# A selective scan on one core: B and C spread by transfers, another order of the projections, and dt*u made by GpSimd

### What is the reference?

```python
xn = layernorm(x, g, b) * (1 + scale) + shift
x_in, z = split(xn @ in_proj_w.T)                 # 1024 channels each
u = silu(causal_conv4(x_in) + conv_b)
dt_r, B, C = split(u @ x_proj_w.T, [64, 80])      # B and C: 16 rows each
dt = softplus(dt_r @ dt_proj_w.T + dt_proj_b)
h[t] = h[t-1] * exp(dt[t] * A) + (dt[t] * u[t]) * B[t]     # per channel and state
y[t] = sum_n h[t, :, n] * C[t, n]
y = (y + u * D_param) * silu(z)
x = x + gate * (y @ out_proj_w.T)
```

### What does the change do?

- The rows B and C leave the PSUM bank once, as 32 rows in SBUF, are written to a buffer in HBM, and are read back on all 128 partitions by eight transfers, one for each group of states (2 rows of B and 2 of C, 1 MB on chip). `pick`, its matmuls and all the copies go. The columns of `x_proj_w` are put in that order ahead of the launch.
- dt*u is made by GpSimd into SBUF and copied by ScalarE into the PSUM bank that the drive reads.
- The projections stand at other steps; the first six parts of the output projection of a chunk are done in its last six steps, and the other ten in the first steps of the next chunk, or after the loop for the last one.

```diff
-        OUT0, Z0, TR, IN0, XP, DT0, BC0 = 2, 18, 34, 37, 55, 58, 59
-        DT_AT, READ, SOFT_AT, ADD_AT = 2, 2, 5, 5
-        STATS, RSTD, NORM = 25, 26, 28
-        OUT_READ = [OUT0 + 4 * t + 6 for t in range(TT)]
-        Z_COPY = [Z0 + 2 * e + 4 for e in range(CT)]
-        Z_SILU = {Z_COPY[2] + 1: (0, 1, 2), Z_COPY[5] + 1: (3, 4, 5), Z_COPY[7] + 1: (6, 7)}
-        TAP = [IN0 + 2 * e + 4 for e in range(CT)]
+        BACK_EARLY = {58 + n: (n // 3, n % 3) for n in range(6)}
+        BACK_LATE = {3: (0, 3), 4: (1, 3)} | {5 + n: (2 + n // 4, n % 4) for n in range(8)}
+        Z_AT = {13 + n: divmod(n, 2) for n in range(2 * CT)}
+        TR = 29
+        IN_AT = {32 + n + n // 3: divmod(n, 2) for n in range(2 * CT)}
+        XP_AT = {54 + n: n for n in range(4)}
+        DT0 = 59
+        DT_AT, READ, SOFT_AT, ADD_AT = 2, 2, 5, 4
+        STATS, RSTD, NORM = 22, 23, 26
+        OUT_READ = [6, 7, 11, 15]
+        Z_COPY = [14 + 2 * e + 3 for e in range(CT)]
+        Z_SILU = {22: (0, 1, 2), 28: (3, 4, 5), 38: (6, 7)}
+        TAP = [i + 3 for i, (e, half) in IN_AT.items() if half]
         U_SILU = {TAP[2] + 3: (0, 1, 2), TAP[5] + 3: (3, 4, 5), TAP[7] + 3: (6, 7)}
-        GATE = {29: 0, 31: 1, 33: 2, 36: 3, 44: 4, 52: 5, 60: 6}
+        GATE = {24: 0, 25: 1, 28: 2, 35: 3, 43: 4, 51: 5, 59: 6}
         GATE_LAST = 2
...
-        bc_parts = r.sb("bc_parts", [2 * BC_ROWS, CH], F32R)
-        bc = r.sb("bc", [P, BC_ROWS, CH])
+        bc_rows = r.sb("bc_rows", [BC_ROWS, CH])
+        bc = r.sb("bc", [P, NG, 2 * G, CH])
...
-            return ([("tr", n, k) for k in range(KD)] + [("in", n, e) for e in range(CT)] + [("xp", n, 0)]
-                    + [("bc", n, q) for q in range(BC_ROWS)])
+            return [("tr", n, k) for k in range(KD)] + [("in", n, e) for e in range(CT)] + [("xp", n, 0)]
         order, weights = before_scan(0), [("in", 0), ("z", 0)]
         for it in range(NCH):
-            order += [("out", it - 1, t) for t in range(TT)] if it else []
             order += [("z", it, e) for e in range(CT)]
             order += before_scan(it + 1) if it + 1 < NCH else []
+            order += [("out", it, t) for t in range(TT)]
             weights += ([("in", it + 1)] if it + 1 < NCH else []) + [("out", it)] + ([("z", it + 1)] if it + 1 < NCH else [])
-        order += [("out", NCH - 1, t) for t in range(TT)]
         seq = {use: n for n, use in enumerate(order)}
         turn_of = {w: n for n, w in enumerate(weights)}
...
+                else:
+                    sp.wait_ge(s["stored"], it * TT * 16)
                 sp.dma_start(x_in[:, :, :], rows(it)).then_inc(s["residual_in"], 16)
...
+            def spread_bc(it):
+
+                wait_freed(sp, "xp", it, 0)
+                for g in range(NG):
+                    if it:
+                        sp.wait_ge(bc_in[g], it * 16)
+                sp.dma_start(bc_dram.rearrange("(r t) -> r t", t=CH), bc_rows[:, :]).then_inc(s["bc_written"], 16)
+                sp.wait_ge(s["bc_written"], (it + 1) * 16)
+                for g in range(NG):
+                    if it:
+                        sp.wait_ge(s["hc_done"], (it - 1) * CG + CG - NG + g + 1)
+                    sp.dma_start(bc[:, g, :, :].rearrange("p r t -> p (r t)"),
+                                 row_on_all(bc_dram[g * 2 * G * CH:(g + 1) * 2 * G * CH])).then_inc(bc_in[g], 16)
+
             load_x(0)
             load_weights("in", 0)
             load_weights("z", 0)
+            spread_bc(0)
             for it in range(NCH):
+                more = it + 1 < NCH
                 if it:
-                    load_residual(it - 1)
                     for t in range(TT - 1):
                         store(it - 1, t)
...
-                if it + 1 < NCH:
+                if more:
                     load_weights("in", it + 1)
                 if it:
                     store(it - 1, TT - 1)
-                if it + 1 < NCH:
+                if more:
                     load_x(it + 1)
                 load_weights("out", it)
-                if it + 1 < NCH:
+                load_residual(it)
+                if more:
                     load_weights("z", it + 1)
-            sp.wait_ge(s["stored"], (NCH - 1) * TT * 16)
-            load_residual(NCH - 1)
+                    spread_bc(it + 1)
             for t in range(TT):
                 store(NCH - 1, t)
...
+            def make_du(it, ct):
+                n = it * CT + ct
+                pool.wait_ge(s["dt_done"], n + 1)
+                pool.wait_ge(s["u_done"], (it + 1) * CT)
+                if n:
+                    pool.wait_ge(s["du_done"], n)
+                nc.gpsimd.tensor_tensor(du_sb[:, :], dt[:, ct % 2, :], u_at(it, ct), ALU.mult).then_inc(s["du_made"], 1)
+
...
-                            wait_freed(pool, "bc", it, 4 * g + G + j)
+                        pool.wait_ge(bc_in[g], (it + 1) * 16)
                     pool.wait_ge(s["scan_done"], G * (gs + 1))
                     if gs >= HC_SLOTS:
                         pool.wait_ge(s["sum_done"], gs - HC_SLOTS + 1)
                     nc.gpsimd.tensor_tensor(hc[:, gs % HC_SLOTS, :, :], h[:, gs % H_SLOTS, :, :],
-                                            bc[:, N + g * G:N + (g + 1) * G, :], ALU.mult).then_inc(s["hc_done"], 1)
+                                            bc[:, g, G:2 * G, :], ALU.mult).then_inc(s["hc_done"], 1)
...
                     if g == ADD_AT and ct + 1 < CT:
                         add_soft(it, ct + 1)
+                    if g == ADD_AT + 1 and ct + 1 < CT:
+                        make_du(it, ct + 1)
...
                                 add_tap(it + 1, e, 0)
+                        if i == DT0 + 2:
+                            add_soft(it + 1, 0)
                         if i == DT0 + 3:
-                            add_soft(it + 1, 0)
+                            make_du(it + 1, 0)
             gate_y(NCH - 1, CT - 1)
...
-                nc.scalar.activation(dt_r[:, :], bank[0:RANK, :], ACT.Copy).then_inc(s["xp_a_done"], 1)
-                nc.scalar.activation(bc_parts[0:BC_ROWS, :], bank[RANK:RANK + BC_ROWS, :], ACT.Copy).then_inc(s["xp_a_done"], 1)
+                if it:
+                    act.wait_ge(s["bc_written"], it * 16)
+                nc.scalar.activation(dt_r[:, :], bank[0:RANK, :], ACT.Copy).then_inc(s["xp_read"], 1)
+                nc.scalar.activation(bc_rows[:, :], bank[RANK:RANK + BC_ROWS, :], ACT.Copy).then_inc(freed("xp", it, 0), 1)
...
+
+            def copy_du(n):
+                act.wait_ge(s["du_made"], n + 1)
+                if n:
+                    act.wait_ge(s["drive_done"], n * NG)
+                nc.scalar.activation(du[:, :], du_sb[:, :], ACT.Copy).then_inc(s["du_done"], 1)
...
             softplus(0, 0)
-            for g in range(NG):
-                spread_bc(0, g)
+            copy_du(0)
             for it in range(NCH):
...
                     decay(gs, 0)
                     if gs >= 2:
                         save_state(gs - 2)
+                    if g == NG - 1 and gs + 1 < TOTAL:
+                        copy_du((gs + 1) // NG)
                     decay(gs, 1)
-                    if it and BC0 + 4 <= i + CG < BC0 + 4 + NG:
-                        spread_bc(it, i + CG - BC0 - 4)
                     if g == SOFT_AT and ct + 1 < CT:
                         softplus(it, ct + 1)
                     if i in Z_COPY:
...
-                        if i == XP + 5:
+                        if i == 60:
                             split_x(it + 1)
-                        if i == DT0 + 4:
+                        if i == DT0 + 3:
                             softplus(it + 1, 0)
-                        if BC0 + 4 <= i < BC0 + 4 + NG:
-                            spread_bc(it + 1, i - BC0 - 4)
...
             def drive(gs):
                 it, i = divmod(gs, CG)
                 ct, g = divmod(i, NG)
                 n = it * CT + ct
                 if g == 0:
-                    dve.wait_ge(s["dt_done"], n + 1)
-                    dve.wait_ge(s["u_done"], (it + 1) * CT)
-                    if gs:
-                        dve.wait_ge(s["drive_done"], gs)
-                    nc.vector.tensor_tensor(du[:, :], dt[:, ct % 2, :], u_at(it, ct), ALU.mult).then_inc(s["du_done"], 1)
                     dve.wait_ge(s["du_done"], n + 1)
                 if ct == 0:
-                    for j in range(G):
-                        wait_freed(dve, "bc", it, 4 * g + j)
+                    dve.wait_ge(bc_in[g], (it + 1) * 16)
                 if gs >= H_SLOTS:
                     dve.wait_ge(s["hc_done"], gs - H_SLOTS + 1)
                     dve.wait_ge(s["state_saved"], gs - H_SLOTS + 1)
                 nc.vector.tensor_tensor(h[:, gs % H_SLOTS, :, :], du[:, :].unsqueeze(1).to_broadcast([P, G, CH]),
-                                        bc[:, g * G:(g + 1) * G, :], ALU.mult).then_inc(s["drive_done"], 1)
```

(89 more changed lines are left out.)

### What does the profiler show before the change?

How to read it: one execution, slowest core, us unless ns; L and a number is a source line. 1 busy time by engine, 2 the same in 40 slices (tenths; PEclk the granted TensorE clock), 3 DMA queues, 4 the chain that set the end, 5 groups by cost and what they waited for, 6 DMA issues and landing times. The chain is left out here.

```text
span 6411.8 us, 62929 instructions
## 1 busy us (share of the span) xinstructions
PE 5640.6 (88%) x20320; PEld 2625.2 (41%) x20320; DVE 4219.5 (66%) x5481; ACT 3001.2 (47%) x5602; POOL 2937.7 (46%) x1520
## 2 busy tenths in 40 slices
PE   6788888888888786998999999999997898979798
PEld 2233333333333332443444444444443344454545
DVE  1989898888888895225777777777762444535354
ACT  3566665747575752331656565565653121212121
POOL 2676676758575753111666666666662000000000
PEclk7989898989999998997999999999998999989899
DMA  2001010100000002322101111111102201020101
GB/s 98 14 20 40 23 36 28 49 29 33 27 33 27 33 27 94 110 106 63 31 21 31 31 31 29 23 31 31 31 11 94 102 15 63 23 93 23 54 31 46
DMA packets 106065, 278.21 MB, mean 43 GB/s; under 512 B 11104, under 2 KB 12352, under 8 KB 99584
## 3 DMA queue, kind: packets, MB, share of 16 engines
q1 hardware_dynamic: 85792, 218.44, 10.9%
q0 software_dynamic: 9216, 33.56, 1.4%
q10 hardware_dynamic: 10784, 22.89, 1.0%
HBM read 207.19 MB, written 67.14 MB: 43 GB/s over the span
## 5 line engine op out<-in xcount | busy, mean ns | idle before, releaser
L436 POOL TENSOR_TENSOR mamba_hc<-mamba_h,mamba_bc 128x1024 f32<-128x1024 f32 x512 | 1213.7, 2371 | 768.5 <-DVE mamba_h L682 550.7
L1396 DVE TENSOR_REDUCE attn_mx<-attn_ps_max 128x1 f32<-128x512 f32 x2048 | 1269.7, 682 | 437.1 <-PE attn_ps_max L1268 432.5
L1251 POOL TENSOR_TENSOR attn_pair_sum<-attn_prob 128x1024 f32<-128x1024 f32 x512 | 1209.8, 2386 | 666.9 <-ACT attn_prob L1362 666.9
L1362 ACT ACTIVATE attn_prob<-attn_ps_s 128x512 f32<-128x512 f32 x2048 | 1061.1, 603 | 621.3 <-PE attn_ps_s L1293 617.8
L835 PE MATMUL mamba_y<-mamba_hc,ident 128*128 128x512 f32 x2048 | 1095.2, 663 | 271.3 <-POOL mamba_hc L436 269.8
L548 ACT ACTIVATE mamba_da<-mamba_dt,mamba_a_neg 128x512 f32<-128x512 f32 x1024 | 703.2, 689 | 815.0 <-DVE mamba_h L682 792.7
L682 DVE TENSOR_TENSOR_SCAN mamba_h<-mamba_da,mamba_state,mamba_h 128x512 f32<-128x512 f32 x768 | 939.4, 1264 | 0.0
L1293 PE MATMUL attn_ps_s<-attn_q_stack,attn_k_stack 100*128 100x512 f32 x2048 | 861.3, 424 | 9.0 <-ACT attn_prob L1362 4.1
L1268 PE MATMUL attn_ps_max<-attn_k_stack,attn_q_stack 98*128 98x512 f32 x2048 | 835.2, 415 | 17.2 <-DMA attn_q_stack<-qk_parts 16.3
L835 PEld LDWEIGHTS mamba_y<-mamba_hc,ident 128*128 128x128 f32 x2048 | 394.4, 207 | 876.4 <-POOL mamba_hc L436 464.6
L672 DVE TENSOR_TENSOR mamba_h<-mamba_du,mamba_bc 128x1024 f32<-128x1024 f32 x512 | 619.4, 1210 | 107.1 <-ACT mamba_state L554 87.0
(11 more groups left out here) (229 smaller groups left out, 6439.7 us busy)
## 6 DMA issues: line engine op xcount, KB each, us to landing
mamba_w<-in_in_proj_w_T SPq DMA_DIRECT2D x16, 2048.0 KB, 7.9
qk_parts<-qkv_pair POOLq DMA_DIRECT2D x64, 512.0 KB
attn_k_stack<-qk_parts SPq DMA_DIRECT2D x96, 256.0 KB
attn_q_stack<-qk_parts SPq DMA_DIRECT2D x96, 256.0 KB
mamba_x_in<-in_x SPq DMA_DIRECT2D x16, 1024.0 KB, 9.9
mamba_w<-in_out_proj_w_T SPq DMA_DIRECT2D x8, 2048.0 KB, 8.8
lin_norm_x<-x_after_L SPq DMA_DIRECT2D x16, 1024.0 KB, 5.6
lin_x_res<-x_after_L SPq DMA_DIRECT2D x16, 1024.0 KB, 5.5
```

What stands on the lines that cost most here:

```text
L436: nc.gpsimd.tensor_tensor(hc[:, gs % HC_SLOTS, :, :], h[:, gs % H_SLOTS, :, :], bc[:, N + g * G:N + (g + 1) * G, :], ALU.mult).then_inc(s[ ...
L1251: nc.gpsimd.tensor_tensor(pair_sum[p % 2][:, at], prob[2 * p % SLOTS][:, at], prob[(2 * p + 1) % SLOTS][:, at], ALU.add).then_inc(s["sum_d ...
L1362: nc.scalar.activation(prob[kt % SLOTS][:, c * CH:(c + 1) * CH], ps_s[n % BANKS][:, :], ACT.Exp).then_inc(s["exp_done"], 1)
L1396: nc.vector.tensor_reduce(mx[hd % 3][:, qt, kc:kc + 1], ps_max[seq % BANKS][:, :], AX.X, ALU.max).then_inc(s["bank_read"], 1)
```

### How fast was the old version?

| | before |
|---|---|
| median of 3 runs | 6408.5 us |
| profiled execution's own time | 6413.47 us |
| its span | 6411.8 us |
| TensorE busy over the span | 5640.6 us (88%) |
| VectorE busy | 4219.5 us (66%) |
| ScalarE busy | 3001.2 us (47%) |
| GpSimd busy | 2937.7 us (46%) |
| GpSimd's product h*C, 512 of them | 2.371 us each |
| in 955 to 975 us, where taps are added: GpSimd busy | 19.71 of 20 us |
| same stretch, VectorE busy | 17.15 of 20 us |

### What was predicted before the run?

VectorE was taken to set the scan's pace. Savings of 22 us net a chunk (176 us over eight), 19 us at the start and 10 us at the end sum to 205 us: 6200 us predicted, range 6120 to 6290.

### Faster or slower?

The edit saved 3.6% of the run time.

The kernel takes 6177.4 us (median of 4 runs, 6175.45 to 6179.18) for 6407.9 us before: a ratio of 0.964, with a 95% interval of 0.9624 to 0.9657, or 230.5 us less. The profiled execution took 6176.69 us, its span is 6175.0 us. Every median in this document is of undisturbed executions: one of the four of the last experiment took 8190.7 us at a granted clock of 0.63 and is left out.

What follows compares the result with a forecast made beforehand.

Steps and rivals of the forecast that it cites:

- its main reason, B and C by transfers: Scan stage: VectorE loses the copies of B and C, some 5.5 us a chunk, and 15.8 us of waiting for TensorE.
- Its step on dt*u: Scan stage: taking dt*u off VectorE saves 14.0 us a chunk of work and 5.5 us of waiting before it.
- 19 us ahead of the scan: Start of the scan: transfers bring down the 24.7 us from first copy of B and C to the drives by 19 us.
- as forecast (4): Turn of a chunk: VectorE waits 4 us for the new product dt*u and its ScalarE copy.
- as forecast (1): Each channel tile: VectorE waits 1 us for the new product dt*u and its ScalarE copy.
- The term for the others' pace: Scan stage: about 8 us a chunk comes back where GpSimd or TensorE now sets the pace.
- The 10 us forecast at the end of the stage: End of the stage: ten of sixteen parts of the 27.70 us projection remain, 10 us less.

Runs made afterwards that it cites:

- the last experiment: Kernel after with dt*u back on VectorE, its second operand the PSUM bank du set to zero once, in place of u in SBUF: 6124.3 us, ratio 0.956.

### Why was the prediction right, and which term of it was wrong?

The forecast of 6200 us (6120 to 6290) held the measured 6177.4 us, and its main reason, B and C by transfers, stands. Its step on dt*u failed, and it did not see the second largest cause. That the number came out within 25 us is partly luck: two misses of over 90 us cancel.

**The main cause: B and C no longer pass through TensorE, ScalarE and VectorE.** With the transfers alone put into the kernel before, the time fell from 6409.3 to 6244.8 us, 164.5 us. The kernel before shows where they come from: over the stage VectorE copied for 39.4 us and waited 110.6 us for the spreading matmuls; here is its timeline in the first steps of a chunk:

```profile
718.20 1.22 DVE L672 TENSOR_TENSOR mamba_h<-mamba_du,mamba_bc 128x1024 f32<-128x1024 f32 x1
719.34 2.45 DVE L682 TENSOR_TENSOR_SCAN mamba_h<-mamba_da,mamba_state,mamba_h 128x512 f32<-128x512 f32 x2
723.05 0.69 DVE L652 COPY mamba_bc<-mamba_work 128x512 f32<-128x512 f32 x1 [1.27 <-PE mamba_work L813]
723.66 1.22 DVE L672 TENSOR_TENSOR mamba_h<-mamba_du,mamba_bc 128x1024 f32<-128x1024 f32 x1
```

A step there takes 5.46 us for 3.48 us undisturbed: after its scans VectorE waits 1.27 us for a spreading matmul and copies for 0.69 us. The first tile of a chunk, measured between drives over six chunks, took 47.8 us; with the transfers alone it takes 31.7, after the whole change 29.8. The other seven together went from 249.2 to 244.9 and 241.4 us. The prediction counted 21.3 us a chunk for these copies and waits, over eight chunks 170 us, and 19 us ahead of the scan. With the transfers alone the trace shows 140.8 us less from the first drive to the last (2326.9 to 2186.1) and a first drive 21.8 us earlier. The 29 us missing from the 170 stand beside the product dt*u, which took 146.4 us in that run for 116.4. How much of the gain is TensorE's, ScalarE's or VectorE's relief was not separated.

**The second cause was not in the prediction: one constant.** The new order adds softplus's parts (the sum that makes dt) after GpSimd's fifth product of a tile, no longer after its sixth. With the transfers in place, this constant alone took the time from 6244.8 to 6151.7 us, 93.1 us; the whole new order with dt*u still on VectorE took 6150.9 us. With the sum at the old place, one event, the end of the sum, let two operations go, VectorE's dt*u and GpSimd's next product, which read SBUF at the same time (timeline of the kernel before):

```profile
869.88 1.27 POOL L412 TENSOR_TENSOR mamba_dt<-mamba_dt,mamba_soft 128x512 f32<-128x512 f32 x1
...
871.11 2.35 POOL L436 TENSOR_TENSOR mamba_hc<-mamba_h,mamba_bc 128x1024 f32<-128x1024 f32 x1
...
871.19 2.83 DVE L664 TENSOR_TENSOR mamba_du<-mamba_dt,mamba_u 128x512 f32<-128x512 f32 x1 [0.53 <-POOL mamba_dt L412]
```

GpSimd began 0.08 us earlier, and VectorE's product of 0.67 us took 2.83 us: it ended 0.56 us after GpSimd's. With the sum a step earlier dt is there already, and VectorE goes first (timeline of the kernel with transfers and the earlier sum):

```profile
414.07 0.67 DVE L641 TENSOR_TENSOR mamba_du<-mamba_dt,mamba_u 128x512 f32<-128x512 f32 x1
...
414.28 2.66 POOL L445 TENSOR_TENSOR mamba_hc<-mamba_h,mamba_bc 128x1024 f32<-128x1024 f32 x1 [1.05 <-DVE mamba_h L658]
```

With transfers and the old sum, the 64 products took 146.4 us and 45 us of waiting in the scan; with the sum moved 70.3 us and 1.9 us. That is 119 us: 76 in the products, which no longer run into GpSimd's so often, and 43 of waiting for dt, which is there in time. It is more than the 93.1 gained, since other waits grow in its place; how the 93.1 divide between the two was not tested. That the long products are a collision and not the work of the operation was tested by itself: with dt*u on VectorE, the whole new order and one operand in PSUM (which makes the values zero and leaves the durations of drives and scans as they were) all of them took 0.68 us, and the kernel fell from 6150.9 to 6124.3 us. The prediction took the mean of 1.75 us that a product shows in the kernel before for the price of the operation and did not ask why that is 2.5 times the copy of the same shape (0.69 us).

**The term that was wrong: dt*u itself.** The prediction booked 19.5 us a chunk for taking dt*u off VectorE, against 1 us of waiting for each tile and 4 us at the turn of a chunk, a net gain of some 68 us over eight chunks. With the sum at its new place there was less to take: dt*u on VectorE cost 87.5 us of work and 1.5 us of waiting in the whole scan, 11 us a chunk. By GpSimd it costs 113.1 us of waiting, 14 us a chunk. With dt*u put back on VectorE the kernel took 6150.9 us: this part of the change loses 26.5 us. Alone in the kernel before, with its earlier sum, it gained 12.4 us (interval of the ratio 0.9971 to 0.999, so some 6 to 19 us): 157.6 us of products and waits went, and 84.1 us of waiting for the copy, 41.9 more for the spreading matmuls and 21.8 more for ScalarE's copies of the states, which have to be made before a buffer of h is written again, came.

The turn of a chunk shows the wait; three engines of the kernel after:

```profile
657.37 2.45 DVE L681 TENSOR_TENSOR_SCAN mamba_h<-mamba_da,mamba_state,mamba_h 128x512 f32<-128x512 f32 x2
664.20 1.23 DVE L671 TENSOR_TENSOR mamba_h<-mamba_du,mamba_bc 128x1024 f32<-128x1024 f32 x1 [4.38 <-ACT mamba_du L577]
...
663.57 0.60 ACT L577 ACTIVATE mamba_du<-mamba_du_sb 128x512 f32<-128x512 f32 x1 [4.36 <-POOL mamba_du_sb L437]
...
659.96 2.36 POOL L461 TENSOR_TENSOR mamba_hc<-mamba_h,mamba_bc 128x1024 f32<-128x1024 f32 x1
662.27 1.27 POOL L437 TENSOR_TENSOR mamba_du_sb<-mamba_dt,mamba_u 128x512 f32<-128x512 f32 x1
```

VectorE's scans end at 659.8. GpSimd then makes its own product of that step (2.36 us), dt*u (1.27) and ScalarE the copy (0.60), and only then the next drive starts: 4.38 us, as forecast (4). Before the second to fifth tile of a chunk the wait is 0 to 1.3 us (2.5 once), as forecast (1). Before the sixth to eighth, beside which GpSimd adds the taps of the next chunk, it is 2.0 to 3.0 us; in the last chunk, which has no taps to add, 0.9 to 1.5 us. So the forecast missed most where GpSimd was known to be full. That it is GpSimd's backlog is read from this difference, not tested: with softplus, its sum and dt*u a step earlier VectorE's wait for the copy fell from 113.1 to 45.5 us, but softplus then came ahead of its matmul, ScalarE stood 133.5 us waiting for that, and the kernel took 6268.6 us.

**The term for the others' pace.** The prediction also booked 8 us a chunk, 64 in all, where GpSimd or TensorE would set the pace. VectorE's waits before its drives for the copies of the states and for GpSimd's product went from 103.6 to 119.2 us over the whole stage, 2 us a chunk.

**The sum.** From 6409.3 us: transfers -164.5, the earlier sum -93.1, the rest of the new order -0.8, dt*u on GpSimd +26.5, which makes 6177.4. These are differences of medians in this order and add up by construction; each of the times has an interval of some 10 us to either side, so the -0.8 is nothing, and the dt*u step changes its sign with what stands beside it. The earlier sum was not tried without the transfers. The 10 us forecast at the end of the stage are there (9.1), but the rest of the order gives 6.3 of them back inside the scan (2098.5 to 2104.8 us from the first drive to the last): with dt*u on VectorE and the whole new order its products took 88.2 us, with the old places and the earlier sum 70.3. Against the forecast, the transfers brought 164.5 us for 189, dt*u lost 26.5 where 68 net were booked, and the new order brought 93.9 for 10, while most of the 64 us for the others' pace did not come. The miss on dt*u (94.5 us) and the constant that the prediction had not counted (93.1 us) cancel. The two belong together: the 157.6 us that dt*u cost in the kernel before were there to be saved, but with the transfers in place the constant saved most of them and not the move. That the same change held such a constant was luck for the number.

### What carries over to other kernels?

When a row's duration is far above that of other rows of its shape and engine, find what it collides with before counting it as work that a move would save: here one step of one constant was worth 93 us, and moving the operation away lost 26.5 us. A transfer that takes 8.9 us to land but can be issued early cost the pacing engine next to nothing (0.5 us of waits), while a spreading matmul and copy in its stream cost 2 us a step. Where a product is handed from the pacing engine to a slower one, add up its chain from the last moment that it can start: at the turn of a chunk GpSimd's own product, dt*u and the copy took 4.2 us, and VectorE stood for all of it. When parts of a change are counted one by one, ask what each is worth beside the others: the same move of dt*u gained 12.4 us in one kernel and lost 26.5 in another.

### What did the runs show of the hardware that was not expected?

VectorE's product of two operands in SBUF and a GpSimd operation on operands in SBUF exclude each other for a whole instruction. With GpSimd first by 0.08 us VectorE took 2.83 us for 0.67; with VectorE first by 0.21 us it took 0.67 us, and GpSimd 2.66 for 2.35. In the four kernels that make dt*u on VectorE from SBUF, 162 products began while such a GpSimd operation ran, 0.07 to 2.1 us after its start, and every one ended 0.55 to 0.56 us after it; the other 94 took 0.67 to 0.70 us. With one of VectorE's operands in PSUM all 64 products took 0.67 to 0.70 us, also in the midst of a GpSimd product, and no drive or scan, each with an operand in PSUM, was stretched (1.19 to 1.23 us and 1.25 to 1.28 us in every kernel). The Trainium skill says the same in the page "SBUF — State Buffer", section "Who interferes with whom": a VectorE instruction with two SBUF inputs and a GpSimd instruction that reads SBUF contend for a read port that they share, and whichever issues first holds it to its end. This case's traces agree: 2.83 us for the one that came second, 0.67 us for the one that came first.
